# G u of the hypergraph layer as three fp32r products of split operands, after W1's second chunk

**Profiler page.** One profiled execution on the slowest core, in us unless ns is written; L12 is line 12 of the kernel. 1 busy time (PEld: TensorE's weight loads), 2 busy tenths in 40 slices (PEclk: granted clock), 3 DMA queues, 4 the chain that ended last, 5 costly groups with the idle time before them and its releaser, 6 DMA issues. The chain is left out here.

```text
span 418.5 us, 7781 instructions
## 1 busy us (share of the span) xinstructions
PE 398.6 (95%) x2644; PEld 360.0 (86%) x2644; DVE 328.5 (79%) x1083; ACT 258.2 (62%) x456; POOL 209.4 (50%) x174
## 2 busy tenths in 40 slices
PE   7979999999999999999999999999999999999871
PEld 6858989989898989989898998989898888989661
DVE  2555969788887979888787978888797988879565
ACT  3447546685847657675765668585765848575662
POOL 0563536465363636555464636646463743746332
PEclk9989999999999999999999999999999999999998
DMA  8710505223161513326161323416161231510102
GB/s 264 286 71 0 202 2 152 81 74 149 51 202 50 177 79 79 123 60 194 52 199 52 99 110 70 180 50 202 51 176 78 64 139 50 152 51 27 50 2 100
DMA packets 19487, 44.48 MB, mean 106 GB/s; under 512 B 4340, under 2 KB 4468, under 8 KB 19444
## 3 DMA queue, kind: packets, MB, share of 16 engines
q1 hardware_dynamic: 19160, 43.20, 31.3%
q10 hardware_dynamic: 288, 0.79, 0.5%
HBM read 35.56 MB, written 8.42 MB: 105 GB/s over the span
## 5 line engine op out<-in xcount | busy, mean ns | idle before, releaser
L262 PE MATMUL ps<-w_hi,h_lo 128*128 128x258 f32 x256 | 73.9, 289 | 0.0
L262 PE MATMUL ps<-w_hi,h_hi 128*128 128x258 f32 x256 | 73.0, 285 | 0.0
L262 PE MATMUL ps<-w_lo,h_hi 128*128 128x258 f32 x256 | 72.3, 282 | 0.0
L672 DVE TENSOR_TENSOR h_lo<-h,h_hi 128x512 fp32r<-128x512 f32 x64 | 57.7, 902 | 15.7 <-ACT h_hi L481 15.7
L872 POOL TENSOR_TENSOR base<-x,b_half 128x1024 f32<-128x1024 f32 x16 | 38.7, 2416 | 54.1 <-DVE f L715 54.1
L478 ACT ACTIVATE h<-ps,vec_cols 128x512 f32<-128x512 f32 x64 | 43.5, 680 | 32.3 <-PE ps L262 31.3
L877 POOL TENSOR_TENSOR q<-sq 128x512 f32<-128x512 f32 x31 | 44.4, 1431 | 30.0 <-ACT sq L485 30.0
L262 PE MATMUL ps<-zt_hi,w_lo 128*128 128x512 f32 x128 | 55.8, 436 | 0.0
L262 PE MATMUL ps<-zt_hi,w_hi 128*128 128x512 f32 x128 | 50.9, 398 | 0.0
L262 PE MATMUL ps<-zt_lo,w_hi 128*128 128x512 f32 x128 | 50.6, 395 | 0.0
L262 PEld LDWEIGHTS ps<-w_lo,h_hi 128*128 128x128 f32 x256 | 48.8, 191 | 0.0
(11 more groups left out here) (104 smaller groups left out, 1012.2 us busy)
## 6 DMA issues: line engine op xcount, KB each, us to landing
xt_in<-in_xt SPq DMA_DIRECT2D x16, 512.0 KB, 7.8
x_in<-in_x SPq DMA_DIRECT2D x16, 512.0 KB, 7.4
out_x<-y SPq DMA_DIRECT2D x15, 512.0 KB, 2.6
at_in<-in_adj_t SPq DMA_DIRECT2D x16, 256.0 KB, 5.6
a_in<-in_adj SPq DMA_DIRECT2D x16, 256.0 KB, 5.9
mask_in<-in_nodemask SPq DMA_DIRECT2D x16, 256.0 KB, 6.4
dn_rows<-dn_dram SPq DMA_DIRECT2D x16, 256.0 KB, 4.7
f<-in_w_t SPq DMA_DIRECT2D x2, 512.0 KB, 9.2
```

Of the source, the lines that this page charges most:

```text
L262: mm = nc.tensor.matmul(o, w[a], m[b], start=first and j == 0, stop=last and j == 2)
L672: V.tensor_tensor(h_lo[:, hc, :], h[:, hc, :], h_hi[:, hc, :].bitcast(F32), ALU.subtract).then_inc(s["h_lo_ready"], 1)
```

**Starting point.**

| what | value |
|---|---|
| time, median of 3 runs | 421.1 us (421.1 to 421.5) |
| profiled execution, own time | 420.35 us |
| its span | 418.5 us |
| TensorE matmul busy | 398.6 us, 95% |
| VectorE busy | 328.5 us, 79% |
| ScalarE busy | 258.2 us, 62% |
| POOL busy | 209.4 us, 50% |
| mean granted TensorE clock | 0.992 of full speed |
| `h_hi` cast on ScalarE, 128x512 | 621 ns mean |
| `base` on POOL, 128x1024 | 2416 ns mean |
| G u products on TensorE (line 402) | 128 records, 381 ns mean |

**Reference program.**

```python
def _L0_gnn_ref(X, adj, mask, Wqk, Wv):
    q, k = jnp.split(X @ Wqk, 2, axis=-1)
    v = X @ Wv
    agg = jnp.einsum('bij,bjd->bid', adj, k * mask[:, :, None])
    w = inv_scale * mask * jnp.einsum('bid,bid->bi', q, agg)
    return jax.nn.softmax(w, axis=1)[:, :, None] * v
def hypergraph_conv(x, adj, W, b):
    H = (adj != 0).astype(x.dtype)
    w = adj.reshape(N, -1)[:, :C]
    xw = jnp.einsum('ncd,hd->nch', x, W)
    Dn = jnp.einsum('nce,ne->nc', H, w)
    Dn = jnp.where(Dn > 0, 1.0 / Dn, 0.0)
    Be = H.sum(axis=1)
    Be = jnp.where(Be > 0, 1.0 / Be, 0.0)
    m = Be[:, :, None] * jnp.einsum('nce,nch->neh', H, xw)
    return Dn[:, :, None] * jnp.einsum('nce,neh->nch', H, m) + b
def _L1_gnn_ref(x, adj, W1, b1, gamma, beta, W2, b2):
    h = jax.nn.relu(hypergraph_conv(x, adj, W1, b1))
    h = layer_norm(h, gamma, beta)
    return hypergraph_conv(h, adj, W2, b2) + x
x = _layernorm(x + _L0_gnn_ref(x, adj, nodemask, Wqk, Wv))
x = _layernorm(x + _L1_gnn_ref(x, adj, W1, b1, gamma, beta, W2, b2))
```

**Patch.**

`gp` and `u` are split into high parts (ScalarE copies) and low parts (POOL subtractions): `u` in the step that uses it, `gp` at the end of the step before. G u of groups 0 to 13 becomes three fp32r products per graph, in the two banks that T and V use, and stands behind W1 chunk 1. VectorE's `final_sum`, which reads it, moves behind `softmax_scale`, and V waits for it. Groups 14 and 15 keep the fp32 product.

```diff
@@ -111,6 +111,8 @@
         rs = sb("rs", [P, GR])
         u0 = sb("u0", [P, GR, W2N])
         u = sb("u", [P, GR, D])
+        u_hi, u_lo = sb("u_hi", [P, GR, D], F32R), sb("u_lo", [P, GR, D], F32R)
+        gp_hi, gp_lo = sb("gp_hi", [P, GR, N], F32R), sb("gp_lo", [P, GR, N], F32R)
         base = sb("base", [P, GR, D])
         f = sb("f", [P, 2, GR, D])
         st2 = sb("st2", [P, GR, 6])
@@ -146,7 +148,6 @@
         ps_first_s = ps[:, 4, :].rearrange("p (g n) -> p g n", g=GR)
         ps_last_q = ps[:, 7, :].rearrange("p (g n) -> p g n", g=GR)
         ps_end = ps[:, 4:6, :].rearrange("p a (b d) -> p (a b) d", d=D)
-        ps_c2 = ps[:, 6:8, :].rearrange("p a (b d) -> p (a b) d", d=D)
 
         s = {name: sem(name) for name in """
             wqk_loaded wv_loaded w1_loaded vec_loaded w2_loaded b2_loaded mrow_loaded
@@ -158,7 +159,7 @@
             cnt_ready cnt1_ready be_ready deg1_ready dinv_ready dn_ready dn_stored dn_rows_loaded
             rr_ready gp_ready r1_ready st1_ready mv1_ready ve1_ready rstd1_ready nmr1_ready x1_ready
             zt_hi_ready zt_lo_ready h_ready h_hi_ready h_lo_ready sq_ready q1_ready q_ready ssq_ready
-            hmu2_ready hvar_ready hve_ready rs_ready u0_ready u_ready
+            hmu2_ready hvar_ready hve_ready rs_ready u0_ready u_ready u_hi_ready u_lo_ready gp_hi_ready gp_lo_ready
             base_ready f_ready st2_ready mv2_ready ve2_ready rstd2_ready nmr2_ready y_ready y2_ready
             """.split()}
         x_loaded = [sem("x_loaded_even"), sem("x_loaded_odd")]
@@ -332,6 +333,7 @@
                 nc.tensor.transpose(ps_p, p_row[:], ident[0:GR, 0:GR]).then_inc(s["pcol_done"], 1)
 
             def v_product(n, ks=ALL):
+                wait(pe, s["f_ready"], (n.n - 1) * GR)
                 for k in ks:
                     for c in range(DC):
                         mm = split_product(ps_v[:, k, :], (xt_hi[:, c, k * N:(k + 1) * N],
@@ -354,7 +356,7 @@
             def w1_product(g, hcs):
                 for hc in hcs:
                     if hc == 2:
-                        wait(pe, s["f_ready"], g.n * GR)
+                        wait(pe, s["ssq_ready"], g.n)
                     for c in range(DC):
                         if hc == 0:
                             pe.wait_ge(s["zt_lo_ready"], g.n * DC + c + 1)
@@ -402,16 +404,24 @@
                     mm = nc.tensor.matmul(o[:, k, :], gp[:, g.par, k, :], u[:, k, :], start=True, stop=True)
                 mm.then_inc(s["c2_done"], len(ks))
 
+            def c2_split_product(g):
+
+                pe.wait_ge(s["gp_lo_ready"], g.n + 1)
+                pe.wait_ge(s["u_lo_ready"], g.n + 1)
+                for k in range(GR):
+                    mm = split_product(ps_v[:, k, :], (gp_hi[:, k, :], gp_lo[:, k, :]),
+                                       (u_hi[:, k, :], u_lo[:, k, :]), True, True)
+                mm.then_inc(s["c2_done"], GR)
+
             def step(g, n, last):
                 t_product(n)
                 z_product(g)
                 s_product(n, ps_s)
-                if last:
-                    pe.wait_ge(s["h_ready"], last.n * HC + HC)
-                    c2_product(last, ALL, ps_c2)
                 w1_product(g, (0,))
                 w_transpose(n)
                 w1_product(g, (1,))
+                if last:
+                    c2_split_product(last)
                 g_product(n)
                 w1_product(g, (2, 3))
                 p_transpose(n)
@@ -504,6 +514,16 @@
                         wait(act, s["u_ready"], g.n * GR)
                     nc.scalar.copy(u0[:, k, :], ps[:, bank[k], 0:W2N]).then_inc(s["u0_ready"], 1)
 
+            def u_high(g):
+                act.wait_ge(s["u_ready"], g.n * GR + GR)
+                wait(act, s["c2_done"], g.n * GR)
+                nc.scalar.copy(u_hi[:], u[:]).then_inc(s["u_hi_ready"], 1)
+
+            def gp_high(g):
+                act.wait_ge(s["gp_ready"], g.n + 1)
+                wait(act, s["c2_done"], g.n * GR)
+                nc.scalar.copy(gp_hi[:], gp[:, g.par]).then_inc(s["gp_hi_ready"], 1)
+
             def final_norm(g, ks=ALL):
                 act.wait_ge(s["nmr2_ready"], g.n * GR + ks[-1] + 1)
                 if ks[0] == 0:
@@ -512,9 +532,11 @@
                     nc.scalar.activation(y[:, g.par, k, :], f[:, g.par, k, :], ACT.Identity, bias=nmr2[:, k:k + 1],
                                          scale=rstd2[:, k:k + 1]).then_inc(s["y_ready"], 1)
 
-            def step(g, n, m, old):
+            def step(g, n, m, last, old):
                 t_copy(n)
                 zt_high(g)
+                if last:
+                    u_high(last)
                 if old:
                     final_norm(old)
                 hidden(g, 0)
@@ -529,6 +551,8 @@
                 u_copy(g, (0, 1))
                 x1_apply(n)
                 u_copy(g, (2, 3))
+                if m:
+                    gp_high(g)
 
             act.dma_start(wqk_raw, wqk_t).then_inc(s["wqk_loaded"], 16)
             act.dma_start(wv_raw, wv).then_inc(s["wv_loaded"], 16)
@@ -555,12 +579,12 @@
             act.wait_ge(s["w2c_ready"], 1)
             act.wait_ge(s["consts_ready"], 1)
             nc.scalar.copy(w2_hi[:, :, 0:D], w2_c[:]).then_inc(s["w2_hi_ready"], 1)
-            step(Group(0, 0), Group(0, 1), Group(0, 2), None)
-            step(Group(0, 1), Group(0, 2), Group(0, 3), None)
+            step(Group(0, 0), Group(0, 1), Group(0, 2), None, None)
+            step(Group(0, 1), Group(0, 2), Group(0, 3), Group(0, 0), None)
             for it in range(1, NG // 2 - 1):
                 for k in range(2):
-                    step(Group(it, k), Group(it, k + 1), Group(it, k + 2), Group(it - 1, k))
-            step(Group(0, NG - 2), Group(0, NG - 1), None, Group(0, NG - 4))
+                    step(Group(it, k), Group(it, k + 1), Group(it, k + 2), Group(it - 1, k + 1), Group(it - 1, k))
+            step(Group(0, NG - 2), Group(0, NG - 1), None, Group(0, NG - 3), Group(0, NG - 4))
             end = Group(0, NG - 1)
             zt_high(end)
             final_norm(Group(0, NG - 3))
@@ -705,7 +729,7 @@
                     V.scalar_tensor_tensor(out=u[:, k, :], in0=u0[:, k, 0:D], scalar=rs[:, k:k + 1], in1=cbeta[:],
                                            op0=ALU.mult, op1=ALU.add).then_inc(s["u_ready"], 1)
 
-            def final_sum(g, ks=ALL, c2=ps_c2, read=None):
+            def final_sum(g, ks=ALL, c2=ps_v, read=None):
 
                 part = slice(ks[0], ks[-1] + 1)
                 dve.wait_ge(s["c2_done"], g.n * GR + ks[-1] + 1)
@@ -752,11 +776,11 @@
                     u_rows(last)
                 zt_low(g)
                 dots(n)
-                if last:
-                    final_sum(last, read=read)
                 softmax_max(n)
                 hidden_low(g, 0)
                 softmax_scale(n)
+                if last:
+                    final_sum(last, read=read)
                 degrees(n)
                 hidden_low(g, 1)
                 if last:
@@ -866,6 +890,17 @@
                 wait(pool, s["x1_ready"], n.n * GR)
                 Q.tensor_tensor(rstd1[:], ve1[:], neg_half[:], ALU.pow).then_inc(s["rstd1_ready"], 1)
 
+            def u_low(g):
+                pool.wait_ge(s["u_hi_ready"], g.n + 1)
+                wait(pool, s["c2_done"], g.n * GR)
+                Q.tensor_tensor(u_lo[:], u[:], u_hi[:].bitcast(F32), ALU.subtract).then_inc(s["u_lo_ready"], 1)
+
+            def gp_low(g):
+                pool.wait_ge(s["gp_hi_ready"], g.n + 1)
+                wait(pool, s["c2_done"], g.n * GR)
+                Q.tensor_tensor(gp_lo[:], gp[:, g.par], gp_hi[:].bitcast(F32), ALU.subtract).then_inc(
+                    s["gp_lo_ready"], 1)
+
             def base_rows(g):
                 pool.wait_ge(s["x1_ready"], g.n * GR + GR)
                 wait(pool, s["f_ready"], g.n * GR)
@@ -903,6 +938,8 @@
                     hidden_rstd(last)
                     pool.wait_ge(s["u_ready"], last.n * GR + GR)
                 r_scale(n)
+                if last:
+                    u_low(last)
                 base_rows(g)
                 square_pair(g, 0)
                 if last:
@@ -912,6 +949,7 @@
                 x1_rstd(n)
                 if m:
                     masked_adj(m)
+                    gp_low(g)
 
             setup()
             first = Group(0, 0)
```

**After the run.** New time over old: 1.102, so slower.

The changed kernel takes 464.4 us (median, 463.9 to 467.1) against 421.3 us for the kernel before on the same chip: ratio 1.102, 95% interval 1.098 to 1.107. It is 43 us slower, outside the range that was forecast.

What follows compares the result with a forecast made beforehand. TensorE was taken to bound the steps the change touches. Losses of 0.6 to 1.0 us a step against 0.37 us saved gave net 3 to 9 us over 14 steps on 421.1 us: 425.5 us, range 416 to 431.

Steps and rivals of the forecast that it cites:

- the sum of the losses: TensorE's waits at W1 chunk 0 (about 0.4 us) and at the transpose (0.2 to 0.4 us): 0.6 to 1.0 us a step.
- slower: Whole kernel: slower than before by over 0.2%, chance 0.67.
- G u as fp32r products saves about 0.37 us a step: TensorE at G u: twelve fp32r products take about 1.36 us instead of 1.73, saving 5.2 us over 14 steps.
- `gp_lo`, ahead of `rs` in POOL's order, makes `rs` 1.1 us, `zt_lo` 0.7 us later, and W1 chunk 0 waits 0.4 us: POOL's 1.43 us `gp_lo` delays `rs` 1.1 us and `zt_lo` 0.7 us; TensorE loses about 0.4 us at W1.
- The transpose behind chunk 0 loses 0.2 to 0.4 us more: TensorE at the transpose: a further loss of 0.2 to 0.4 us, since the dot products follow `zt_lo`.
- The loss of 0.6 to 1.0 us a step exceeds the saving.: TensorE's step: waits outweigh the shorter G u by net 0.2 to 0.6 us, 3 to 9 us over 14 steps.
- VectorE's work beside POOL's longer stretches may stretch too: VectorE beside POOL's added work: instructions may take longer; no size given.

**Why the prediction was wrong.**

The forecast was 425.5 us, the time is 464.4. What failed is the sum of the losses, 0.6 to 1.0 us a step: it followed the delay of the new low parts as far as the product W1 and stopped there, and it put the later place of G u at nothing. A step became 3.3 us longer, and nearly all of that comes from the place, which delays `xt_lo`, the operand that VectorE makes for T, the first product of the next step. So "slower" came out mainly for another reason than the one given, which is luck; only in part, since with the two holds described below out of the way a step still took 24.92 us against 24.00, and the splits are what was left.

- *G u as fp32r products saves about 0.37 us a step.* The saving exists and is a little smaller. The twelve products occupy 1.43 us where they wait for nothing and 1.50 in the changed kernel, instead of 1.73 (they start 0.119 us apart, not 0.11 to 0.115). With POOL's low parts, `base` and the masked adjacency out of the way a step took 23.70 us instead of 24.00: 0.30 us, 4 us in 14 steps.
- *`gp_lo`, ahead of `rs` in POOL's order, makes `rs` 1.1 us, `zt_lo` 0.7 us later, and W1 chunk 0 waits 0.4 us.* Right in size, for 7 of 13 steps: counted from T's start, `rs` came 1.23 us later and `zt_lo` 0.77 us, and W1 started 2.21 us after S, the product ahead of it, where 1.71 us is its distance without a wait. In the other six steps, those whose T ran at half clock, W1 did not wait. POOL's order is also not the only way to this delay: VectorE's `hve`, from which `rs` is computed, took 1.26 us beside `gp_lo` instead of 0.17 and ended 0.02 us after it. Which of the two sets `rs` is open, since `gp_lo` behind `rs` was not tried. The delay did not set the time of the kernel: with the low parts cut to 4 columns per graph the changed kernel took 465.5 us. W1's wait was gone, but T ran at half clock in nine steps instead of six, and the mean step stayed 27.3 us.
- *The transpose behind chunk 0 loses 0.2 to 0.4 us more.* Wrong: it follows its product by 0.23 us, at the pace of the products. The dot products ended in time.
- *"The loss of 0.6 to 1.0 us a step exceeds the saving."* This is the sum that failed: a step took 27.29 us on average against 24.00. "VectorE's work beside POOL's longer stretches may stretch too" named the kind of thing, without place or price. The price was in the trace of before: the low part `h_lo` took 1.62 us beside `base`, 0.68 alone.

The main cause is that the place moved work of VectorE and POOL into the last stretch before `xt_lo`, where VectorE's queue had no idle time. With the place alone, G u still one fp32 product and no splits, the kernel took 464.7 us and its step 27.3 us, as long as the changed kernel's. (It ran on another chip, on which the kernel before took 427.7 us, so its ratio is 1.088 where the change has 1.102.) Three parts make up the cause.

First, `final_sum` (1.23 us) waits for the later G u and stands behind `softmax_scale`; POOL's `base` waits for it, starts 0.25 us before the second `h_lo`, and holds that for 2.05 us (2.73 against 0.68). V is the product whose output VectorE reads as `r` on the way to `xt_lo`, and T wants `xt_lo` 9.09 us after V's start. Counted from V's start, `r` comes 1.45 us later. All of this is the hold and not the moved sum: the second `h_lo` starts 2.08 us ahead of V now and started 1.49 us ahead of it before, so the queue is 0.59 us early when the hold of 2.05 us begins. The Trainium skill, "SBUF — State Buffer", section "SBUF: two separate sides", says that VectorE and GpSimd share one pair of ports as an exclusive lock, held for a whole instruction by whichever starts first; VectorE needs it in a 2-port mode, or with two SBUF inputs against a GpSimd instruction that reads SBUF. The trace agrees: `h_lo`, with two SBUF inputs, ends 0.55 us after `base`. With `base` cut to 4 columns per graph the changed kernel took 444.0 us, though POOL's next sum still held `h_lo` to 1.76 us; with both edits, `h_lo` again at 1.76 us, `r` came 0.50 us late, by the same account.

Second, POOL's masked adjacency `am` used to wait for the transfer of the mask until `nmr` and `xt_lo` had run. Now the transfer is issued 2.65 us earlier against V and POOL asks for it 1.45 us later, so it has landed: `am` starts 0.06 us before `nmr` and holds it for 1.05 us, which delays `xt_lo` at once. With `am` made to wait for `xt_lo` the changed kernel took 445.5 us. With both edits it took 430.3 us.

Third, TensorE waits 2.09 us ahead of T, and behind six of 13 such pauses T ran at a granted clock of 0.50, the 1.2 GHz level: in the step from 185.77 us it took 4.45 us from T's start to the product behind it instead of 2.88. With the pause at 1.30 or 1.03 us this did not happen in any step.

The splits are a second cost behind the first. With both holds gone, cutting the low parts took the time from 430.3 to 414.4 us, 1.2 us a step: 0.5 us ahead of W1, 0.4 us ahead of T, where `h_lo` is held again (1.76 us against 0.68), and 0.2 us at G u. With only one of the holds gone it was not tried.

What stays open: the runs with a short `base` leave out its computation as well as the hold, and a second buffer for `base`, which would let all of it run before `final_sum`, was not tried, nor was the late G u with `final_sum` in its old place in VectorE's order. On the chip of these runs the last kernel, 414.4 us, is 13 us faster than the kernel before, and the 0.30 us a step explain 4 of them.

**What to carry to other kernels.**

When a product moves, follow everything that waits for its result, on every engine's queue, until the next step's first input; do not stop at the first wait found. A small engine whose operation may start only after that result can collide with another engine's work even though it idles for microseconds before, so ask where its operations will land, and price the hold from instructions that are long beside it and short without it. A stall that seems certain can cost nothing on average behind a larger one: only with the larger one removed did the splits show their price. And count the time of an operation against the product that sets the deadline (here V and T): an operation that runs later in the step can still be early by that measure, which tells a late start from a hold.

**What the runs showed of the hardware.**

- A VectorE instruction of four elements a partition (`nmr`) takes 0.16 us alone and 1.22 us when a POOL tensor operation of 128x512 has started 0.06 us before it. Order decides: where `h_lo` began 0.03 us ahead, it took 0.68 us and POOL's sum 1.80 instead of 1.29.
- Not every VectorE instruction is held: the four `bn_stats` of `f`, which read one tensor, took 1.39 us beside a POOL sum in the changed kernel, and 1.39 us with POOL idle in the kernel with a short `base` and the later `am`. One with a single input was, though: `hve`, four elements a partition, took 1.26 us beside `gp_lo` and 0.17 before.
- Pauses of TensorE of 2.09 us were followed by half clock in six steps of 13 in the changed kernel, in seven of 13 with the place alone and in nine of 13 with the low parts cut short; pauses of 1.30 and of 1.03 us in none. Which of the longer pauses are followed by it, the runs do not tell.
